# The last state of a gated graph network transposed by VectorE in 32x32 squares instead of by TensorE

## The edit

For groups 0 to 12 the transposition on TensorE is left out. VectorE transposes the last state `h[L]` within each square of 32x32 into `h_squares`. Four DMAs per group load x once more from HBM in the order of those squares (`x_squares`, 2,048 runs of 128 bytes per group), GpSimd adds the two, and four DMAs store the sum to its place, again in 2,048 runs of 128 bytes. Before the next load into the same `x_squares` buffer SyncE waits until its store has landed. Groups 13, 14 and 15 keep the transposition on TensorE; groups 13 and 14 were already added by GpSimd from `out_rows`.

```diff
+    x_blocks = x.rearrange("g (j a) (i b) -> i a g j b", a=SQ, b=SQ)
+    out_blocks = out.rearrange("g (j a) (i b) -> i a g j b", a=SQ, b=SQ)
...
+            def quadrant(tile, i):
+                return tile[i * SQ:(i + 1) * SQ, :].rearrange("a (g j b) -> a g j b", j=QUADS, b=SQ)
+
+            def load_squares(g, p):
+                for i in range(QUADS):
+                    sp.dma_start(quadrant(x_squares[p], i), x_blocks[i][:, bass.ts(g, PER), :, :]) \
+                        .then_inc(x_squares_loaded[p], 16)
+
             def store(g, p):
-                sp.wait_ge(out_ready, g + 1)
-                store_rows(g, p)
+                sp.wait_ge(squares_ready, g + 1)
+                for i in range(QUADS):
+                    sp.dma_start(out_blocks[i][:, bass.ts(g, PER), :, :], quadrant(x_squares[p], i)).then_inc(stored[p], 16)
...
             for g in range(STORES_BEHIND):
                 load_after(g, g % 2)
+                if g < 2:
+                    load_squares(g, g)
             with sp.Fori(0, (GROUPS - 2 - STORES_BEHIND) // 2) as it:
                 for p in range(2):
                     load_after(2 * it + (STORES_BEHIND + p), p)
                     store(2 * it + p, p)
+                    sp.wait_ge(stored[p], 16 * QUADS * (it + 1))
+                    load_squares(2 * it + (p + 2), p)
...
+            def residual(st):                       # GpSimd
+
+                pool.wait_ge(squares_made, st.g + 1)
+                pool.wait_ge(x_squares_loaded[st.parity], 16 * QUADS * (st.pair + 1))
+                pool.tensor_tensor(x_squares[st.parity][:, :], h_squares[st.parity][:, :], x_squares[st.parity][:, :],
+                                   ALU.add).then_inc(squares_ready, 1)
+
             def slot(s, it):                        # GpSimd
+                for st in gates(s - 3, it):
+                    if st.l == L - 1 and st.n < FINAL.n - 2:
+                        residual(st)
...
-            def residual(st):                       # VectorE
-
-                dve.wait_ge(out_transposed, st.g + 1)
+            def squares(st):
+
+                dve.wait_ge(h_done[st.l], st.g + 1)
                 if st.g0 >= 2 or st.in_loop:
-                    dve.wait_ge(stored[st.parity], 16 * st.pair)
-                dve.tensor_tensor(out_rows[st.parity][:, :, :].rearrange("n b d -> n (b d)"), ps_out[:, :],
-                                  x_all[:, bass.ts(st.g, COLS)], ALU.add).then_inc(out_ready, 1)
+                    dve.wait_ge(squares_ready, st.g - 1)
+                dve.transpose(h_squares[st.parity][:, :], h[L][st.parity][:, :]).then_inc(squares_made, 1)
...
-                    elif st.l == L - 1 and s != FINAL.n:
+                    elif st.l == L - 1 and s > FINAL.n:
                         transpose_out(st)
```

More of the change, by code:

```diff
@@ L62, in gnn_residual_kernel @@
     out_v = out.rearrange("b n d -> n b d")
+    SQ = 32
+    QUADS = P // SQ
+    x_blocks = x.rearrange("g (j a) (i b) -> i a g j b", a=SQ, b=SQ)
+    out_blocks = out.rearrange("g (j a) (i b) -> i a g j b", a=SQ, b=SQ)
     ctx = ExitStack()
@@ L80, in gnn_residual_kernel @@
         out_rows = [sb(f"out_rows{p}", [P, PER, D]) for p in range(2)]
+        x_squares = [sb(f"x_squares{p}", [P, COLS]) for p in range(2)]
+        h_squares = [sb(f"h_squares{p}", [P, COLS]) for p in range(2)]
         ident = sb("ident", [P, P])
@@ L129, in gnn_residual_kernel @@
         stored = [sem(f"stored{p}") for p in range(2)]
-        final_stored = sem("final_stored")
+        late_stored, final_stored = sem("late_stored"), sem("final_stored")
         w_loaded, wih_loaded, whh_loaded, b_loaded = sem("w_loaded"), sem("wih_loaded"), sem("whh_loaded"), sem("b_loaded")
@@ L152, in gnn_residual_kernel @@
         rows_copied, late_out_ready = sem("rows_copied"), sem("late_out_ready")
+        x_squares_loaded = [sem(f"x_squares_loaded{p}") for p in range(2)]
+        squares_made, squares_ready = sem("squares_made"), sem("squares_ready")
         class Step:
@@ L254, in load_after @@
                 load_adj(g + 2, p)
+            def quadrant(tile, i):
[4 more added lines that the diff above has]
+                        .then_inc(x_squares_loaded[p], 16)
             def store(g, p):
-                sp.wait_ge(out_ready, g + 1)
-                store_rows(g, p)
+                sp.wait_ge(squares_ready, g + 1)
+                for i in range(QUADS):
+                    sp.dma_start(out_blocks[i][:, bass.ts(g, PER), :, :], quadrant(x_squares[p], i)).then_inc(stored[p], 16)
             def store_rows(g, p):
-                sp.dma_start(out_v[:, bass.ts(g, PER), :], out_rows[p][:, :, :]).then_inc(stored[p], 16)
+                sp.dma_start(out_v[:, bass.ts(g, PER), :], out_rows[p][:, :, :]).then_inc(late_stored, 16)
             STORES_BEHIND = 4
@@ L279, in _ @@
                     store(2 * it + p, p)
+                    sp.wait_ge(stored[p], 16 * QUADS * (it + 1))
+                    load_squares(2 * it + (p + 2), p)
             for g in range(GROUPS - 2 - STORES_BEHIND, F - 2):
                 store(g, g % 2)
+                if g + 2 < F - 2:
+                    sp.wait_ge(stored[g % 2], 16 * QUADS * (g // 2 + 1))
+                    load_squares(g + 2, g % 2)
             for k, g in enumerate((F - 2, F - 1)):
@@ L284, in _ @@
                 store_rows(g, g % 2)
-            sp.wait_ge(out_ready, F)
+            sp.wait_ge(out_ready, 2)
             sp.dma_start(out_v[:, F * PER:, :],
                          final_rows[:, :].rearrange("n (b d) -> n b d", d=D)).then_inc(final_stored, 16)
-            sp.wait_ge(stored[0], 16 * (GROUPS // 2))
-            sp.wait_ge(stored[1], 16 * (GROUPS // 2 - 1))
+            sp.wait_ge(stored[0], 16 * QUADS * (GROUPS // 2 - 1))
+            sp.wait_ge(stored[1], 16 * QUADS * (GROUPS // 2 - 2))
+            sp.wait_ge(late_stored, 32)
             sp.wait_ge(final_stored, 16)
@@ L448, in copy_rows @@
             def copy_rows(st):
-                act.wait_ge(out_transposed, st.g + 1)
-                act.wait_ge(stored[st.parity], 16 * st.pair)
+                act.wait_ge(out_transposed, st.g - (F - 3))
                 act.copy(out_rows[st.parity][:, :, :].rearrange("n b d -> n (b d)"), ps_out[:, :]).then_inc(rows_copied, 1)
@@ L629, in final_residual @@
                 for k, cols in enumerate(HALVES):
-                    dve.wait_ge(out_transposed, st.g + 1 + k)
+                    dve.wait_ge(out_transposed, 3 + k)
                     dve.tensor_tensor(final_rows[:, cols], OUT_BANKS[k][:, cols],
@@ L714, in slot @@
                     elif st.l == L - 1 and s < FINAL.n:
-                        residual(st)
+                        squares(st)
                 if s in V_TAKEN:
@@ L746, in transpose_out @@
                     pe.wait_ge(rows_copied, 1)
-                elif st.g0 or st.in_loop:
-                    pe.wait_ge(out_ready, st.g)
                 transpose4(ps_out, h[L][st.parity]).then_inc(out_transposed, 1)
```

## The computation

```python
# x: (64, 128, 128) f32, adj: (64, 128, 128) i32, three layers, OUT = 128
h = jnp.maximum(_layernorm(x, axis=-1), 0.0)
A = (adj != 0).astype(x.dtype)
for i in range(3):
    m = jnp.einsum('bnd,de->bne', h, weight[i])
    aggr = jnp.einsum('bst,bsd->btd', A, m)
    gi = aggr @ w_ih.T + b_ih
    gh = h @ w_hh.T + b_hh
    r = sigmoid(i_r + h_r)
    z = sigmoid(i_z + h_z)
    n = tanh(i_n + r * h_n)
    h = (1.0 - z) * n + z * h
out = x + h
```

## Baseline

| what | value |
|---|---|
| time, median of 3 runs | 298.63 us (298.36 to 298.75) |
| span of the profiled execution | 296.4 us |
| busy: TensorE, VectorE, GpSimd, ScalarE | 96%, 81%, 73%, 58% |
| chain that ended last, share of TensorE | 78% |
| granted TensorE clock, tenths, every slice but the last | 9 |
| `ps_out` transpositions, 4 matmuls per group | 273 ns each |
| VectorE add of x to `ps_out` (L640), 128x512 | 685 ns |
| VectorE `h` (L601), 128x512 from SBUF to SBUF | 751 ns mean, 100 to 220 us |
| loads of x and adj, issue to landing | 2.9 and 3.3 us for 256 KB |
| store of rows, issue to landing | 2.3 us for 256 KB |

### One profiled run, no edit

One profiled execution on the slowest core, in us unless ns is written; L12 is line 12 of the kernel. 1 busy time (PEld: TensorE's weight loads), 2 busy tenths in 40 slices (PEclk: granted clock), 3 DMA queues, 4 the chain that ended last, 5 costly groups with the idle time before them and its releaser, 6 DMA issues.

```text
span 296.4 us, 5207 instructions
## 1 busy us (share of the span) xinstructions
PE 284.1 (96%) x1541; PEld 238.1 (80%) x1541; DVE 238.8 (81%) x466; ACT 170.9 (58%) x292; POOL 216.5 (73%) x169
## 2 busy tenths in 40 slices
PE   7989899999999999999999999999999999999992
PEld 6767678887888888887888888888888878888881
DVE  3999759699797979889797988979799977355365
ACT  3664557654655654665565566566456656664761
POOL 2599588785796977869597877968687697774671
PEclk9999999999999999999999999999999999999998
DMA  8351002003120302112030201203010100100103
GB/s 218 79 169 42 0 1 73 0 3 106 35 74 0 106 3 64 42 35 71 0 106 0 88 18 35 71 0 106 0 35 1 37 0 0 38 0 1 38 0 106
DMA packets 27359, 13.37 MB, mean 45 GB/s; under 512 B 1616, under 2 KB 27344, under 8 KB 27344
## 3 DMA queue, kind: packets, MB, share of 16 engines
q1 hardware_dynamic: 26544, 12.79, 15.1%
q10 hardware_dynamic: 800, 0.39, 0.5%
HBM read 8.98 MB, written 4.19 MB: 44 GB/s over the span
## 4 chain that ended last, share of the span: by engine, by line
PE 78%; DVE 11%; issue 5%; POOL 2%; DMA 2%; ACT 1%; SPq 0%; DVEq 0%; POOLq 0%
PE ps_g L772 12%; PE ps_r L779 7%; PE ps_r L780 7%; PE ps_r L781 7%; PE ps_t L725 6%; PE ps_z L781 6%; PE ps_z L780 6%; PE ps_z L779 6%; PE ps_hn L779 4%; PE ps_in L779 3%; PE ps_in L780 3%; PE ps_in L781 3%; PE ps_hn L781 3%; PE ps_hn L780 3%; DVE relu_nat L557 3%
## 5 line engine op out<-in xcount | busy, mean ns | idle before, releaser
L322 POOL TENSOR_TENSOR zd<-h,n 128x512 f32<-128x512 f32 x46 | 60.5, 1315 | 33.2 <-ACT n L458 33.2
L458 ACT ACTIVATE n<-rh,bi 128x512 f32<-128x512 f32 x47 | 34.1, 725 | 77.4 <-DVE rh L594 77.4
L588 DVE SCALAR_TENSOR_TENSOR rh<-ps_hn,bh,r 128x512 f32<-128x512 f32 x48 | 35.8, 745 | 42.9 <-issue 38.8
L329 POOL TENSOR_TENSOR zd<-z,zd 128x512 f32<-128x512 f32 x47 | 63.0, 1339 | 5.9 <-ACT z L440 0.2
L335 POOL TENSOR_TENSOR h_lo<-h,h_hi 128x512 fp32r<-128x512 f32 x30 | 41.5, 1382 | 2.9 <-ACT h_hi L471 2.9
L312 POOL TENSOR_TENSOR h<-h_hi,h_lo 128x512 f32<-128x512 f32 x16 | 26.0, 1630 | 22.1 <-DVE h_lo L574 22.1
L434 ACT ACTIVATE r<-ps_r,b_rz 128x512 f32<-128x512 f32 x48 | 32.9, 685 | 15.2 <-PE ps_r L781 15.2
L772 PEld LDWEIGHTS ps_g<-mask_all,nat 128*128 128x128 f32 x256 | 33.5, 191 | 2.8
L594 DVE TENSOR_TENSOR rh<-ps_in,rh 128x512 f32<-128x512 f32 x47 | 32.1, 683 | 3.7 <-PE ps_in L781 3.1
L601 DVE TENSOR_TENSOR h<-n,zd 128x512 f32<-128x512 f32 x45 | 35.0, 778 | 0.0
L772 PE MATMUL ps_g<-mask_all,nat 128*128 128x128 f32 (+1 forms) x256 | 33.7, 274 | 0.0
(11 more groups left out here) (114 smaller groups left out, 673.1 us busy)
## 6 DMA issues: line engine op xcount, KB each, us to landing
x_all<-in_x_dram SPq DMA_DIRECT2D x16, 256.0 KB, 2.9
adj_raw<-in_adj_dram SPq DMA_DIRECT2D x16, 256.0 KB, 3.3
out_dram<-out_rows SPq DMA_DIRECT2D x15, 256.0 KB, 2.3
out_dram<-relu_nat SPq DMA_DIRECT2D x1, 256.0 KB, 2.3
whh_nat<-in_L_gnn_w_hh_dram ACTq DMA_DIRECT2D x1, 192.0 KB, 3.6
w_nat<-in_L_gnn_weight_dram SPq DMA_DIRECT2D x1, 192.0 KB, 4.0
wih_nat<-in_L_gnn_w_ih_dram ACTq DMA_DIRECT2D x1, 192.0 KB, 5.0
bi<-in_L_gnn_b_ih_dram SPq DMA_DIRECT2D x1, 1.5 KB, 4.9
```

Source lines behind the costliest of these rows:

```text
L322: pool.tensor_tensor(zd[st.ring][:, :], state(st.l, st)[:, :], n_sb[st.ring][:, :], ALU.subtract) \
L329: pool.tensor_tensor(zd[st.ring][:, :], z_sb[st.ring][:, :], zd[st.ring][:, :], ALU.mult) \
L458: act.activation(n_sb[st.ring][:, :], rh[st.ring][:, :], ACT.Tanh, bias=bi[:, 2:3]).then_inc(n_done[st.l], 1)
L588: dve.scalar_tensor_tensor(out=rh[st.ring][:, :], in0=ps_hn[:, :], scalar=bh[:, 2:3], in1=r_sb[st.ring][:, :], op0=ALU.add, op1=ALU.mult). ...
```

## Timing with the edit

Run time stayed within half a per cent, up by 0.3%.

The kernel takes 299.48 us (299.14 to 300.79, 20 runs) against 298.74 us (298.36 to 300.0, 20 runs): a ratio of 1.003, 95% interval 1.0017 to 1.0043. The forecast was 293.8 us, faster; it is slower by 0.3%.

A forecast was written before the change was run, and what follows sets the result against it. The prediction took TensorE to bound the kernel where the change acts: 298.6 - 5.6 for transpositions + 0.8 (0.5 for loads at the head, 0.3 for small slips) = 293.8 us, between 291.8 and 299.0.

The forecast's parts named there:

- pauses of 0.48 and 1.54 us on GpSimd: GpSimd's idle times before its next two differences, claimed to take up the added pass of about 1.3 us within two slots.
- read GpSimd's updates over a microsecond after they are made: Claim that VectorE reads GpSimd's updates over a microsecond after they are made, given with the pauses that absorb the added pass.
- Two slots of three already run at the short pace, so nothing else holds the pipeline at the long one: TensorE's slots: 5.53 us without the output transposition, 5.96 us with it; only the transposition was claimed to cause the longer pace.
- VectorE exchanges one pass for another, no change: VectorE swaps its 685 ns add for one 128x512 pass put at 0.7 to 0.8 us; claimed no change.
- The four transpositions are worth 0.43 us to TensorE: Four transpositions leave TensorE in each of 13 slots, claimed to save 13 x 0.43 = 5.6 us.
- slow 128-byte packets: Rival on the queue: packets cost 80 ns or more, loads come late, about 335 us; slower by over 0.2% had chance 0.17.
- 27 to 60: Assumed ns per shorter packet on the queue: 7 to 15 us per group on 16 engines, within its 16.6 us.

## Review

### Why the prediction was wrong

**The main cause.** The forecast was 5.7 us too low (293.8 against 299.5 us). The added pass of 1.28 us per group on GpSimd costs 4.1 us of it: with the add cut to 16 of 512 columns, everything else in place, the kernel takes 295.4 us instead of 299.5. The prediction had charged it with nothing, as taken up by pauses of 0.48 and 1.54 us on GpSimd. That is the step that failed: the pauses took up the pass's length, but not what it does to VectorE. The pass costs by two routes:

- *A longer queue that meets VectorE.* VectorE's new state (two inputs and the output in SBUF, 0.68 us) does not run beside a pass of 128x512 on GpSimd: it ended 0.54 to 0.56 us after that pass's end each time that it met one. While GpSimd had pauses, 8 of 47 new states met one; with the added pass 25 of 47, because GpSimd then starts its next pass about when it has released the new state. In the last twelve slots the added pass costs 4.9 us (72.94 against 68.02 with the narrow add). In two steps there, 3.0 us of it, TensorE waits for a late new state, up to 1.93 us; the prediction had VectorE read GpSimd's updates over a microsecond after they are made, and before the longest of these waits it stood 1.27 us for one. A queue that is made as long with a 128x4 power, with hardly an element moved, costs as much in these slots (72.77), though only 0.6 us over the whole kernel (296.0 us), because the loop became 4.1 us shorter with it. The wait of the add for the squares, up to 3.29 us, costs nothing: it stands with the narrow add too.
- *The pass itself beside VectorE.* Another 1.4 us of the 4.9 fall in a step in which VectorE's scale of the normalized rows met the added pass, 1.72 us instead of 0.69. In the loop the pass lies beside VectorE's mask, which takes 1.18 us; with the power in place of the add it takes 0.43 and the loop 133.30 us instead of 135.62. But the mask took 1.18 us before the change too, beside another pass, so this is no new loss against the kernel before.

**"Two slots of three already run at the short pace, so nothing else holds the pipeline at the long one": wrong.** VectorE holds it. The two short slots proved nothing: VectorE's row of mask, centring and scale for a new group runs through them, some 12 us without a pause of note, and TensorE meets its end only in the slot behind, where it waits for `rh`. Before the change this showed as a gap of 0.27 us in every second group, where the scale took 1.67 instead of 0.69 us, and the prediction did not look for it; with the transpositions gone the scale takes 1.71 us and the gap stands in every group, 0.37 us with the longer step behind it. So 5.6 us of TensorE work brought, with the GpSimd pass nearly gone, only 298.7 - 295.4 = 3.3 us, and none of it in the loop (137.42 against 137.46 us). When VectorE's transposition was cut to 32 columns as well (0.20 instead of 0.70 us), another 4.8 us came out: 290.6 us, the loop at TensorE's pace of 5.53 us per slot. How much of that is the 0.5 us per group itself and how much GpSimd's passes falling elsewhere (the mask took 0.44 us instead of 1.35) stays open. A TensorE that is busy for 96% did not mean that TensorE alone bounds the loop: it already waited 0.3 us in two groups for VectorE.

**"VectorE exchanges one pass for another, no change": right of the pass alone,** 0.70 for 0.685 us, and wrong of VectorE, which was busy for 6.8 us more: it pays in its other passes for what GpSimd does.

**What was right.** The four transpositions are worth 0.43 us to TensorE, and once nothing else held it, all slots of the loop ran at the short pace that the prediction read from the rows.

**Where the added pass stands matters more than its length.** Moved to the end of its slot everywhere, it made the kernel take 328.5 us: it lies then, with the two passes behind it, on the four centring passes, which take 3.98 us in place of 0.86, and after TensorE had waited for up to 2.3 us its granted clock fell, to 0.53 in one stretch of 2 us, which makes about 10.5 of the 29 us. Moved only after the loop, it left the time at 299.6: one step fell by 1.4 us, another rose by 2.1. And with the pass cut to 16 columns the loop was 1.8 us longer, because a difference came to lie on the centring. So the sum of one pass's length says little here; the 4.1 us are a balance of +4.9 in the last slots, +0.8 ahead of the loop and -1.8 in it, with 0.1 after.

**The rival that the prediction feared, slow 128-byte packets, was none.** With the same bytes in 512-byte runs the kernel took 299.2 us, and its stretches stayed within 0.1 us. SyncE waited at most 1.5 us for a store, and GpSimd's added pass never for its x.

What stays open: 0.3 us between the last slot and the end (11.2 against 10.9 us) was not traced to a cause.

### What to carry to other kernels

Before work is moved to GpSimd, look at which VectorE passes it will lie beside, not at GpSimd's idle time: here 13 passes of 1.28 us, put where the pauses could hold them, cost 4.1 us, and elsewhere in the slot 29 us more. Before work is taken off the busiest engine, look for the small gaps that it has already and at what ends them: a gap of 0.27 us in every second group told that VectorE was next. With the transpositions gone from TensorE and the GpSimd pass nearly gone, 0.5 us per group less on VectorE was worth 4.8 us, more than the 3.3 us that those two steps had brought. A run that only shortens one pass also moves all others against each other, so read the durations of the neighbours before a gain is put down to the pass.

### What the runs showed of the hardware

- VectorE's new state (128x512, two f32 inputs in SBUF) that started during a GpSimd pass of 128x512 ended 0.54 to 0.56 us after it; alone it takes 0.68 us. The f32 passes that centre (128x128, one SBUF input) and the int32 mask are held up as well (3.98 for 0.86 us; 1.18 for 0.43 us). Passes with an input in PSUM kept their 0.67 to 0.76 us.
- It goes the other way too: a difference of GpSimd that takes 1.28 us alone took 1.73 us at 235.93, beside the scale.
- VectorE's transposition in 32x32 squares, 128x512 f32, took 0.70 us in all 13 cases, beside GpSimd passes or not.
- GpSimd's power on 128x4 left VectorE's passes alone (the mask took 0.43 us inside one), but took 1.45 to 1.48 us instead of 1.02 in the loop where it began during a held-up new state.
- After TensorE had stood for 2.26 us its granted clock was 0.53 over 2 us, and its passes of 128x512 started 0.43 us apart instead of 0.23.
- Packets of 128 bytes were cheap. The queue's engine time rose from 0.151 x 16 x 296.4 = 716 us to 0.250 x 16 x 297.6 = 1,190 us. Leaving out the 6,656 packets of the old stores at the mean of 27 ns, 54,700 packets took 654 us: about 12 ns each, an estimate, where the prediction had put 27 to 60. The run with the same bytes in 512-byte runs agrees: its queue took 904 us, 286 less, with 53,248 packets of 128 bytes exchanged for 13,312 of 512.
